# Reordering the expert pairs: hidden turn after the up matmuls, down-weight cast one pair earlier

**Profiler page.** The page is one execution under the profiler, slowest core; times in us unless marked ns, Lnnn a source line. Parts: engine busy times, 40 slices in busy tenths (PEclk is TensorE's granted clock), DMA queues, the critical chain, the costliest instruction groups (busy, mean ns, idle before and its releaser), DMA issues.

```text
span 1095.3 us, 29733 instructions
## 1 busy us (share of the span) xinstructions
PE 1043.8 (95%) x9832; PEld 506.5 (46%) x9833; DVE 857.5 (78%) x1331; ACT 639.9 (58%) x1334; POOL 503.9 (46%) x540
## 2 busy tenths in 40 slices
PE   5998899999999999899999999999999999989998
PEld 3534333333333333345544556666666666634443
DVE  6976999999999996398878927777777777758283
ACT  3323688888888889735521226767677676722020
POOL 6631143334333433435872945666777766510000
PEclk9997999999999999999999999999999999989999
DMA  9163111121112110044200077877887788458261
GB/s 258 30 168 104 38 53 46 46 73 58 44 45 75 55 44 25 18 141 151 77 1 1 1 279 255 267 260 269 306 279 244 233 310 302 160 186 269 69 227 39
DMA packets 72409, 150.66 MB, mean 138 GB/s; under 512 B 19460, under 2 KB 20868, under 8 KB 72356
## 3 DMA queue, kind: packets, MB, share of 16 engines
q1 hardware_dynamic: 52404, 109.51, 31.3%
q0 software_dynamic: 18304, 38.86, 10.9%
q10 hardware_dynamic: 1648, 1.58, 0.4%
HBM read 223.90 MB, written 38.80 MB: 240 GB/s over the span
## 4 chain that ended last, share of the span: by engine, by line
PE 67%; DVE 17%; issue 8%; ACT 4%; DMA 3%; SPq 1%; POOL 1%; DVEq 0%; ACTq 0%; POOLq 0%
PE PS L1483 15%; PE PS L1360 13%; PE PS L1465 8%; DVE maxes L1558 6%; PE PS L1274 5%; PE PS L1502 5%; PE PS L1223 4%; DVE max_low L1558 4%; PE PS L1155 4%; PE PS L1252 3%; PE PS L1443 3%; ACT att L1004 2%; PE PS L1327 2%; DMA ring<-in_L_ffn_wg_dram 2%; PE PS L1444 2%
## 5 line engine op out<-in xcount | busy, mean ns | idle before, releaser
L1004 ACT ACTIVATE att<-PS 128x512 f32<-128x512 f32 x576 | 312.6, 594 | 52.2 <-PE PS L1252 45.4
L1274 PE MATMUL PS<-att,v_head 128*32 128x256 f32 (+1 forms) x2560 | 178.7, 370 | 0.9 <-POOL att L793 0.9
L1558 DVE TENSOR_REDUCE maxes<-PS 128x2 f32<-128x1024 f32 (+2 forms) x192 | 172.6, 938 | 1.9 <-PE PS L1160 1.8
L1360 PE MATMUL PS<-XN,att 128*128 128x512 f16 x768 | 168.2, 381 | 0.3 <-ACT w_att L1066 0.3
L1558 DVE TENSOR_REDUCE max_low<-PS 128x2 f32<-128x1024 f32 x128 | 153.1, 1208 | 5.5 <-PE PS L1155 3.6
L919 POOL DMA_INDIRECT w_att<-xn_rows,idx x96 | 98.6, 1027 | 76.9 <-DVE idx_y L1880 52.4
L793 POOL TENSOR_SCALAR_AFFINE_SELECT att<-att 128x512 f32<-128x512 f32 (+1 forms) x96 | 75.1, 790 | 127.9 <-ACT att L1004 127.1
L1252 PE MATMUL PS<-att 50*128 50x512 f16 (+1 forms) x640 | 112.1, 363 | 14.2 <-ACT att L1004 11.8
L1155 PE MATMUL PS<-att 48*128 48x512 f16 (+7 forms) x768 | 116.0, 326 | 9.4 <-DVE max_low L1558 3.9
L1360 PEld LDWEIGHTS PS<-XN,att 128*128 128x128 f16 x768 | 75.0, 98 | 91.5 <-issue 2.8
L1062 ACT ACTIVATE w_att<-PS 128x512 f32<-128x512 f32 x32 | 19.1, 598 | 158.8 <-PE PS L1360 158.7
(11 more groups left out here) (205 smaller groups left out, 1786.5 us busy)
## 6 DMA issues: line engine op xcount, KB each, us to landing
ring<-in_L_ffn_wg_dram SPq DMA_DIRECT2D x96, 512.0 KB
XT<-in_L_ffn_wg_dram SPq DMA_DIRECT2D x96, 512.0 KB
ring<-in_L_ffn_wd_dram SPq DMA_DIRECT2D x96, 256.0 KB
XT<-in_L_ffn_wd_dram SPq DMA_DIRECT2D x96, 256.0 KB
ring<-choice_y SPq DMA_DIRECT2D x16, 1024.0 KB, 5.8
att<-q_stacks SPq DMA_DIRECT2D x60, 128.0 KB, 2.5
xn_rows<-ring SPq DMA_DIRECT2D x16, 256.0 KB, 3.2
out_dram<-X SPq DMA_DIRECT2D x16, 256.0 KB, 5.8
```

What stands on the lines that cost most here:

```text
L1004: act.activation(probs[:, n0 % RING, u * BANK:(u + 1) * BANK], bank((2 * n0 + u) % EXP_BANKS), ACT.Exp, scale=HD ** -0.5 / QK_SCALE ** 2). ...
L1274: mm = pe.matmul(PS[32 * r:32 * r + 32, at:at + qn], v_head[b][:, kt, :], probs[:, (NS * b + s) % RING, a:a + qn], start=s in (0, NS0), st ...
L1360: mm = pe.matmul(bank(2 * (n % 2) + k), shared_w[:, 2 * k + w, C * s + c, at:at + P], v[:, c, tokens], start=(c == 0 and w == 0 and v is x ...
L1558: last = dve.reduce_max(out, src, AXX)
```

**Starting point.**

| what | value |
|---|---|
| median of 3 runs | 1097.29 us (1097.12 to 1098.16) |
| the profiled execution | 1097.12 us, span 1095.3 us |
| TensorE matmul busy | 1043.8 us (95%) |
| VectorE busy | 857.5 us (78%) |
| ScalarE busy | 639.9 us (58%) |
| GpSimd busy | 503.9 us (46%) |
| stretch 800 to 840 us: TensorE, VectorE, ScalarE busy | 39.63, 29.61, 27.44 us |
| granted TensorE clock there | 1.00 of full speed |

**Task.**

```python
x = x + attention(layernorm(x))          # x: 2 x 1024 x 512, 32 heads
flat = layernorm(x).reshape(2048, 512)
comb = top-4 softmax gates over 64 experts
g = silu(einsum('nd,edf->nef', flat, wg))        # wg, wu: 64 x 512 x 128
u = einsum('nd,edf->nef', flat, wu)
routed = einsum('ne,nef,efd->nd', comb, g * u, wd)   # wd: 64 x 128 x 512
shared = einsum('nsh,shd->nd', silu(flat @ swg) * (flat @ swu), swd)
x = x + routed + shared
```

**Change tried.** On TensorE the turn of the hidden rows goes from ahead of the up matmuls to behind them, and it is that of pair n - 1 and no longer of pair n - 2. On ScalarE the copy of the turned hidden rows goes behind the high cast of the hidden rows and is also that of pair n - 1, and the high cast of the down weights is that of pair n, last in the iteration. On VectorE the low part of the down weights, still that of pair n - 1, goes behind the low part of the hidden rows and the copy of y. No instruction is added or removed; the steps behind the loop follow.

```diff
@@ ScalarE, expert_pairs @@
                     if not (last and j == JP - 1):
                         turned_tokens(n + 1, j + 1)
-                    if not (first and j < 2):
-                        hidden_turned(n - 2, (j - 2) % JP)
-                    if not last:
-                        next_tokens(i + 1 + (j + 1) // JP, (j + 1) % JP)
+                        if not last:
+                            next_tokens(i + 1 + (j + 1) // JP, (j + 1) % JP)
                     silu(n, j)
+                    e_high(n, j)
                     if not (first and j < 1):
-                        down_high(n - 1, (j - 1) % JP, i if j else i - 1)
-                    e_high(n, j)
+                        hidden_turned(n - 1, (j - 1) % JP)
+                    down_high(n, j, i)
@@ ScalarE, behind the loop @@
-            hidden_turned(PAIRS - 2, JP - 2)
             hidden_turned(PAIRS - 1, JP - 1)
-            down_high(PAIRS - 1, JP - 1, LANE_TILES - 1)
@@ TensorE, expert_pairs @@
                     if not (last and j == JP - 1):
                         turn_slots(n + 1, j + 1, i)
-                    if not (first and j < 2):
-                        turn_hidden(n - 2, (j - 2) % JP)
                     expert_up(n, j, i)
+                    if not (first and j < 1):
+                        turn_hidden(n - 1, (j - 1) % JP)
                     if not (first and j < 2):
                         expert_down(n - 2, (j - 2) % JP)
@@ TensorE, behind the loop @@
-            turn_hidden(PAIRS - 2, JP - 2)
             turn_hidden(PAIRS - 1, JP - 1)
@@ VectorE, expert_pairs @@
                     expert_hidden(n, j)
-                    if not (first and j < 1):
-                        down_low(n - 1, (j - 1) % JP)
                     e_low(n, j)
                     if not (first and j < 2):
                         expert_y(n - 2, (j - 2) % JP, i if j >= 2 else i - 1)
+                    if not (first and j < 1):
+                        down_low(n - 1, (j - 1) % JP)
```

**Forecast.** TensorE was taken to bound the expert stage, with VectorE's late low part just exceeding its period. 1097.3 us before, plus 3 for that chain, less 1 at the end of the loop, gave 1099.3 us, range 1093.5 to 1107.

**Effect.** Change in run time: +1.4%.

The changed kernel takes 1112.8 us (1111.9 to 1113.8), the kernel before 1097.24 us: a ratio of 1.0138, 95% interval 1.0122 to 1.0154, so slower by about 15.5 us. The profiled execution took 1116.5 us, 3.7 us above the median; its span is 1114.7 us, 19.4 more than before. It serves for the mechanism, the medians for the size.

A forecast was written before the change was run, and what follows sets the result against it.

The forecast's parts named there:

- the sign: Whole kernel: slower than before, given a chance of 0.46, against 0.27 for faster and 0.27 for the same.
- The change removes no instruction, so TensorE keeps its 3.21 us: Expert loop on TensorE: same instructions, so the period was taken as 3.21 us a pair, about 308 us for 96 pairs.
- A change of precision: TensorE's order in a pair: one change of precision fewer, 0.03 us a pair, behind the range's lower end of 1093.5 us.
- The chain on VectorE: Down weights' low part, last on VectorE: chain 3.38 us against TensorE's 3.32, about 0.03 us a pair, +3 us in all.
- TensorE sets the time of the stage: Expert stage: down matmuls start 3.21 us apart with no waits between, so 96 pairs cost about 308 us.
- Nothing to gain in the loop: Steady expert loop: the moved turns and earlier cast gain only if TensorE waited for them, and it did not.
- The end of the stage: End of the loop: TensorE's one 1.9 us wait for the last low hidden part shrinks, about 1 us less.
- Down weights cast earlier, which late loads would now hold: ScalarE: down weights cast some 2 us earlier after their load, so a late load holds ScalarE; widens the range upward.

The follow-up runs named there:

- the half turns: Changed kernel with each hidden turn written as two matmuls of 64 columns in the halves of the array: 1103.1 us; with VectorE's old order as well, 1091.0 us.

**Why the prediction had the sign and missed the size.**

**The main cause.** The change put the turns of the hidden rows, matmuls of 128 columns, between the up and the down matmuls, which have 64 columns. TensorE then changes form four times a pair and not twice, and each change costs 0.11 us that nothing hides. The pair takes 3.43 us and not 3.21. That is 0.22 x 95 = 21 us of added TensorE time, of which 15.5 us are left in the median. With TensorE's part of the change alone, on the kernel before, the kernel took 1114.5 us, as much as the whole change, at the same 3.43 us a pair. With nothing but the form of the hidden turns altered to 64 columns, in the same place, the changed kernel took 1103.1 us and not 1112.8; with VectorE's old order as well it took 1091.0 us at 3.21 us a pair.

**"The change removes no instruction, so TensorE keeps its 3.21 us": wrong, and this is the step that failed.** The forecast counted the two hidden turns as 0.11 us wherever they stand and put the changes of form at nothing. In the new place the turns also lengthen the up group by 0.10 us (1.88 us from its first matmul to the next group, 1.78 before), and they take 0.22 us from the first turn to the down matmuls. The trace before already held the sign: the first weight load of the slot turns, behind the 64-column down matmuls, started together with its matmul, and so did the first load of the up matmuls behind the 128-column turns, while the loads of the down matmuls behind the up ones, both of 64 columns, started 0.2 us ahead. When two more such changes were added, with no wait and no matmul more, the period went to 3.66 us and the time to 1132.9 us. The Trainium skill says in "TensorEngine Tiling (Array Packing)", under Key Properties: "Changing tiling mode (not just tile) drains the TensorE". The trace agrees that each such change costs time, 0.11 us at full clock; it does not show the drain itself.

**A change of precision: not what costs.** The forecast's lower end, 1093.5 us, took 0.03 us a pair for one change of precision fewer. No run shows such a cost. The order has two changes between fp32 and fp16 in a pair before as well as after. With the turns in the form of 64 columns the step from the fp32 up matmuls to the fp16 turns is still there, and the up group takes 1.77 us, no more than before.

**The chain on VectorE: right as a mechanism, but not what bound, and sized too small.** The forecast had the low part of the down weights, moved last in VectorE's list, hold the down matmuls: a chain of 3.38 us against 3.32 on TensorE, the missing 0.06 us halved because two pairs would share it, so 3.24 us a pair and +3 us in all. In the changed kernel the low part ends 0.41 us ahead of the down matmuls, because the slower TensorE leaves it room. That the forecast had the sign is therefore luck. Take TensorE's loss away and the limit appears: with the half turns and the new VectorE order a pair takes 3.27 us on average, the whole 0.06 us above 3.21, and the kernel 1103.1 us; with VectorE's old order it is 3.21 us and 1091.0 us. So the late low part costs 12 us there, and 18 us with the turns behind the down matmuls (1107.8 against 1089.7 us), four to six times the 3 us foretold. Longer periods explain half to two thirds of it (0.06 x 95 = 6 us; 0.13 x 95 = 12 us, from 3.32 against 3.19 us a pair); the traces of those two slower runs also show TensorE waiting about 5 us for up weights, against 0.3 and 1.4 us with VectorE's old order.

**TensorE sets the time of the stage: right. Nothing to gain in the loop: not quite.** TensorE sets the time after the change as well. But the forecast read one stretch without waits and took the whole loop to have none, and before, TensorE lost 2.3 us to waits between 700 and 940 us. With the half turns, ScalarE's new order and VectorE's old one the kernel took 1091.0 us at the same 3.21 us a pair, 7.7 us less than the kernel before measured beside it. How this divides between ScalarE's order and the end of the stage was not tried.

**The end of the stage: right in direction, too small.** One microsecond was foretold. The wait of 1.9 us for the last low part is 0.4 us after. From the last up matmul to the first shared one it is 9.2 us before (957.11 to 966.34) and 7.0 after (979.88 to 986.88), and the stretch behind the stage is 1.1 us shorter. In the 20 us around the end the granted clock was 0.83 before, that is about 6.8 us at 1.2 GHz, right behind the 1.9 us in which TensorE had stood still; after the change it was 1.00.

**Down weights cast earlier, which late loads would now hold: seen, small.** ScalarE waited for such loads 2.7 us in all. It reached TensorE at least once, if what the profile leaves unnamed there is such a load: near 888 us ScalarE's high cast starts 1.10 us late, VectorE's low part follows it, and the down matmuls wait 1.40 us.

**Where the other 5 us went.** The profiled execution shows 20.5 us of the 21 at the end of the stage. It adds up as 21.0 for the longer period, 3.6 for more waits in the loop, 2.2 less at the end of the stage and 1.8 less because the stage began earlier. The stop near 846 us alone is 5.1 us of its waits, and the execution was 3.7 us above the median. So without that stop the loop waits less than it did before. With TensorE's order alone it had no idle time at all between 700 and 940 us, where the kernel before lost 2.3 us: a slower loop absorbs late weights. That and the shorter end lead from 21 us towards the 15.5 of the median; the median itself has no trace, and how it divides is not shown.

**What to carry to other kernels.**

When matmuls are reordered, write down the form (128 or 64 columns) of each group in order and count the changes: here one costs 0.11 us at full clock, 10 us over 96 pairs. Groups of one form belong side by side, or the odd one is rewritten in its neighbours' form, which here cost nothing. A second limit close behind the first is worth pricing too: the late VectorE step was invisible in the changed kernel and cost 12 to 18 us as soon as TensorE was quick again.

**What the runs showed of the hardware that was not expected.**

- A change of matmul form costs time that the profile books as busy. TensorE showed 40.00 us busy of 40 with 375 matmuls after (720 to 760 us), and with 400 before (680 to 720 us). Busy share did not tell it; the count of matmuls in a stretch and the start of a group's first weight load did.
- Four matmuls of 64 columns with four weight loads took the same 0.11 us as two of 128 columns, when their neighbours had 64 columns too.
- GpSimd's scatters of the results took longer in the changed kernel, 1.6 to 1.7 us on average where they had taken 1.2 us, with the same data; GpSimd is not on the path, and the cause was not looked for.
